# Head mixing of attention probabilities in 64x64 quarters of TensorE over pairs of tiles, with every batch written out

## The diff under test

1. The mix is done for a pair of tiles at once. In the layout the partition is now (query, head), so that the first 64 partitions hold four queries and the last 64 the other four. The mixer is 64 columns wide, and each former 128x128 by 128x128 matmul becomes four: rows in two halves of 64, which go to banks M0 and M1, and keys in two halves of 64, which go to the two halves of the partitions; each streams 64 columns.
2. VectorE makes both mixers of a pair in one reciprocal and one tensor_tensor; both banks are copied out for each pair, M0 by ScalarE and M1 by VectorE. Bank V is gone: values and project use M0, k_turn and local_values use M1.
3. There is no loop: all sixteen batches are written out, with an order of their own for the first, the fourteen in the middle and the last. The last does not prepare a following batch and has its own closing steps, and its loads for a next layer are left out. "mixers", "join" and "weigh" are now placed as steps of their own.
4. The last of the six hidden blocks (42 rows of 128) goes down in whole rows, the rows behind it being zeros in the weights.

```diff
-LAG = 2
-PB = LAG + 1
+PAIRS = TILES // 2
+PB = 3
 GR = 4
+RH = 2
+HI = RI // RH
...
+    steps = [("scores", 0), ("scores", 1)]
+    for m in range(PAIRS):
+        steps += [("scores", n) for n in (2 * m + 2,) if n < TILES] + [("mix", m)]
+        steps += [("scores", n) for n in (2 * m + 3,) if n < TILES]
+    return steps
...
+    for c in range(CHUNKS):
+        steps += [("values", c)] + [("project", c // 2)] * (c % 2)
+    return steps
...
+        steps += [("join", l, t) for t in range(TW)] + [("weigh", l, u) for u in range(TW * QUADS)]
...
+ORDER = """
+expand.0 part.0 expand.1 part.1 bound qkv.0.0 scores.0 expand.2 join.0.0 scores.1 qkv.0.1 q_turn.0.0 join.0.1 part.2
...
+FIRST_ORDER = """
+expand.0 part.0 expand.1 part.1 expand.2 qkv.0.0 part.2 join.0.0 expand.3 scores.0 scores.1 qkv.0.1 q_turn.0.0
...
+LAST_ORDER = """
+expand.0 part.0 expand.1 part.1 expand.2 bound qkv.0.0 scores.0 part.2 join.0.0 expand.3 scores.1 qkv.0.1 part.3
...
+def program():
+
+    end = [("end", *step) for step in BEHIND]
+    assert sorted(step_order()) == sorted(first_order()) == sorted(batch_steps())
+    assert sorted(last_order() + AHEAD) == sorted(batch_steps() + end)
+    steps = [(step, 0) for step in AHEAD]
+    for b in range(B - 1):
+        steps += [(step, b + (step in AHEAD)) for step in (step_order() if b else first_order()) if b or step not in BEHIND]
+    return steps + [(step[1:], B) if step[0] == "end" else (step, B - 1) for step in last_order()]
...
-        return ["M"]
-    if kind in ("values", "project", "local_values", "k_turn"):
-        return ["V"]
+        return ["M0", "M1"]
+    if kind in ("values", "project"):
+        return ["M0"]
+    if kind == "local_values":
+        return [LOCAL]
...
+        "x_turn": ["F0", "F1"], "qkv": ["F0", "F1", "F2"], "q_turn": ["F3"], "k_turn": [K_TURN],
...
+K_TURN = LOCAL = "M1"
+BANKS = ["S0", "S1", "M0", "M1", "F0", "F1", "F2", "F3"]
...
-        row_sum = sb("row_sum", [PB])
-        row_inv = sb("row_inv", [2])
+        row_sum = sb("row_sum", [4])
+        row_inv = sb("row_inv", [2, 2])
         probs = sb("probs", [PB, N])
-        mixer_n = sb("mixer_n", [2, P])
+        mixer_n = sb("mixer_n", [2, 2, GH * HI])
...
-                if step not in AHEAD:
-                    return (self.b - ago) * fillings[k] + ahead[k] + filling[step, k]
-                if self.first:
-                    return early[step, k]
-                return (self.b - ago - 1) * fillings[k] + ahead[k] + filling[step, k]
+                return filling[step, self.b - ago, k]
 
             def was_filled(self, step, k):
 
-                return not self.first or (early[step, k] > 1 if step in AHEAD else ahead[k] + filling[step, k] > 1)
+                return filling[step, self.b, k] > 1
 
             def run(self, eng, steps):
 
-                def go(list_of_steps, b, first, early=False):
-                    for step in list_of_steps:
-                        if step[0] not in steps or step in BEHIND and first:
-                            continue
-
-                        self.b, self.first = (b + 1, False) if step in AHEAD and not early else (b, first)
+                for step, b in steps_of_all:
+                    if step[0] in steps:
+                        self.b, self.first = b, b == 0
...
-        def store_mixed(eng, copy, now, n):
-
-            c, m = n // CT, n % CT
+        def store_mixed(eng, copy, now, m, r):
+
+            c, k, at = m // (CT // 2), f"M{r}", m % (CT // 2) * 2 * RI
             if now.past(c):
-                eng.wait_ge(filled["V"], now.fill(("values", (c - 1) % CHUNKS), "V", ago=not c))
-            copy(mixed[:, :, :, m * RI:(m + 1) * RI],
-                 bank["M"][:].rearrange("p (j g i) -> p j g i", j=TW, g=GH)).then_inc(emptied["M"], 1)
+                eng.wait_ge(filled["M0"], now.fill(("values", (c - 1) % CHUNKS), "M0", ago=not c))
+            eng.wait_ge(filled[k], now.fill(("mix", m), k))
+            to = mixed[:, :, :, at:at + 2 * RI].rearrange("p j g (t r i) -> p t (j g) r i", t=2, r=RH)[:, :, :, r, :]
+            copy(to, bank[k][:].rearrange("p (t c i) -> p t c i", t=2, i=HI)).then_inc(emptied[k], 1)
...
-            def mix(step, n):
-                pe.wait_ge(mixer_done, now.at(mixer_done, n + 1))
-                if now.was_filled(step, "M"):
-                    pe.wait_ge(emptied["M"], now.fill(step, "M") - 1)
-                for j in range(TW):
-                    last = mm(bank["M"][:, j * P:(j + 1) * P], probs[:, n % PB, j * P:(j + 1) * P],
-                              mixer_n[:, n % 2, :], start=True, stop=True)
-                last.then_inc(filled["M"], 1)
+            def mix(step, m):
+                pe.wait_ge(mixer_done, now.at(mixer_done, m + 1))
+                for k in banks_of(step):
+                    if now.was_filled(step, k):
+                        pe.wait_ge(emptied[k], now.fill(step, k) - 1)
+                for t in range(2):
+                    for j in range(TW):
+                        for r in range(RH):
+                            rows = slice(r * (P // RH), (r + 1) * (P // RH))
+                            at = (t * TW + j) * GH * HI
+                            for half in range(2):
+                                keys = slice(half * (P // 2), (half + 1) * (P // 2))
+                                last = mm(bank[f"M{r}"][keys, at:at + GH * HI],
+                                          probs[rows, (2 * m + t) % PB, j * P + keys.start:j * P + keys.stop],
+                                          mixer_n[rows, m % 2, t, :], start=True, stop=True)
+                            if t and j == TW - 1:
+                                last.then_inc(filled[f"M{r}"], 1)
...
-                    m = hidden_rows(i)
-                    last = mm(bank[k][:, 0:D], hidden[0:m, i, t * P:(t + 1) * P], w_2[0:m, i, :],
+                    last = mm(bank[k][:, 0:D], hidden[:, i, t * P:(t + 1) * P], w_2[:, i, :],
                               start=(i == 0), stop=(i == HC - 1))
...
+                before = (n - PB) // 2
                 if n >= PB:
-                    act.wait_ge(filled["M"], now.fill(("mix", n - PB), "M"))
+                    act.wait_ge(filled["M1"], now.fill(("mix", before), "M1"))
                 elif not now.first:
-                    act.wait_ge(filled["M"], now.fill(("mix", TILES - 1), "M", ago=1))
+                    act.wait_ge(filled["M1"], now.fill(("mix", PAIRS + before), "M1", ago=1))
+                if now.past(n // 2 - 1):
+                    act.wait_ge(inv_done, now.at(inv_done, n // 2 - 1))
                 fn(probs[:, n % PB, :], bank[k][:], ACT.Exp, bias=neg_max[:, n % 2:n % 2 + 1],
-                   accum_out=row_sum[:, n % PB:n % PB + 1]).then_inc(emptied[k], 1)
-
-            def mix(step, n):
-                if n % 2:
-                    return
-                act.wait_ge(filled["M"], now.fill(step, "M"))
-                store_mixed(act, nc.scalar.copy, now, n)
+                   accum_out=row_sum[:, n % 4:n % 4 + 1]).then_inc(emptied[k], 1)
+
+            def mix(step, m):
+                store_mixed(act, nc.scalar.copy, now, m, 0)
...
-                    rows = slice(TAIL_G, TAIL_G + TAIL)
-                    fn(gelu[0:TAIL, i % 2, :], bank[k][rows, :], ACT.Gelu, bias=b_1[l][rows, BLOCKS - 1:BLOCKS])\
+                    rows = slice(TAIL_G, P)
+                    fn(gelu[0:P - TAIL_G, i % 2, :], bank[k][rows, :], ACT.Gelu, bias=b_1[l][rows, BLOCKS - 1:BLOCKS])\
...
-            def mixers(n):
-
-                k = f"S{n % 2}"
-                dve.wait_ge(emptied[k], now.fill(("scores", n), k))
-                if now.past(n - 1):
-                    dve.wait_ge(mixer_done, now.at(mixer_done, n - 1))
-                v.reciprocal(row_inv[:, n % 2:n % 2 + 1], row_sum[:, n % PB:n % PB + 1]).then_inc(inv_done, 1)
-                if now.past(not (n < 2)):
-                    dve.wait_ge(filled["M"], now.fill(("mix", (n - 2) % TILES), "M", ago=n < 2))
-                dve.wait_ge(inv_done, now.at(inv_done, n + 1))
-                v.tensor_scalar(mixer_n[:, n % 2, :], mixer[:].rearrange("p g i -> p (g i)"),
-                                row_inv[:, n % 2:n % 2 + 1], None, ALU.mult).then_inc(mixer_done, 1)
+            def mixers(step, m):
+
+                for t in range(2):
+                    dve.wait_ge(emptied[f"S{t}"], now.fill(("scores", 2 * m + t), f"S{t}"))
+                if now.past(m - 1):
+                    dve.wait_ge(mixer_done, now.at(mixer_done, m - 1))
+                v.reciprocal(row_inv[:, m % 2, :], row_sum[:, m % 2 * 2:m % 2 * 2 + 2]).then_inc(inv_done, 1)
+                if now.past(not (m < 2)):
+                    dve.wait_ge(filled["M1"], now.fill(("mix", (m - 2) % PAIRS), "M1", ago=m < 2))
+                dve.wait_ge(inv_done, now.at(inv_done, m + 1))
+                shape = [P, 2, GH * HI]
```

(130 more changed lines are left out.)

195 lines of the change are left out of this document (95 added, 100 removed), and 9 rows, old and new, of tables (FEED_AT, GATE_AT).

## What the kernel has to compute

```python
def attention(x, Wqkv, bqkv, Wpre, Wpost, Wout, bout):     # 16 heads of 16, 512 tokens
    q, k, v = rope and split of x @ Wqkv.T + bqkv
    logits = jnp.einsum('bhid,bhjd->bhij', q, k) * SCALE
    logits = jnp.einsum('bhij,gh->bgij', logits, Wpre)
    attn = jax.nn.softmax(logits, axis=-1)
    attn = jnp.einsum('bhij,gh->bgij', attn, Wpost)
    out = jnp.einsum('bhij,bhjd->bhid', attn, v)
    return out.transpose(0, 2, 1, 3).reshape(b, n, DIM) @ Wout.T + bout

def layer(x, ...):                                         # twice: 8 heads of 64, windows of 128
    q, k, v = heads of shift_token(x) @ wqkv               # q, k: l2norm, scale, rotary
    x = x + local_attention(q, k, v) @ wo
    h = layernorm(shift_token(x)) @ w1 + b1
    a, g = jnp.split(h, 2, axis=-1)                        # 682 hidden features each
    return x + (a * gelu(g)) @ w2 + b2

xn = layernorm(x)
x + attention(xn) * silu(layer(layer(xn)))
```

## The kernel as it stood

| what | value |
|---|---|
| time, median of three runs | 5783.68 us (5781.62 to 5785.23) |
| time of the profiled execution, its span | 5776.03 us, 5774.5 us |
| PE busy, matmuls | 5549.4 us (96%), 48336 |
| PEld busy (weight loads) | 4599.6 us (80%) |
| DVE busy | 3780.9 us (65%) |
| ACT busy, POOL busy | 2649.4 us (46%), 2645.7 us (46%) |
| mean granted TensorE clock | 0.986 |
| DMA | 49 GB/s over the span |
| chain that ended last | PE 87%, issue 5%, DVE 5%, ACT 1%, POOL 1% |
| last stretch, 5700 to 5774.5 us | PE busy 49.78 of 74.50 us |

### One profiled run, no edit

One profiled execution on the slowest core, in us unless ns is written; L12 is line 12 of the kernel. 1 busy time (PEld: TensorE's weight loads), 2 busy tenths in 40 slices (PEclk: granted clock), 3 DMA queues, 4 the chain that ended last, 5 costly groups with the idle time before them and its releaser, 6 DMA issues.

```text
span 5774.5 us, 138883 instructions
## 1 busy us (share of the span) xinstructions
PE 5549.4 (96%) x48336; PEld 4599.6 (80%) x48336; DVE 3780.9 (65%) x9938; ACT 2649.4 (46%) x6527; POOL 2645.7 (46%) x2315
## 2 busy tenths in 40 slices
PE   7999999999999999999999999999999999999998
PEld 5888878788787887878878788787877878778786
DVE  6666766666766667666676666766667676566665
ACT  4444544345443454534445344454444544445443
POOL 4344444444544445444354444544444444445443
PEclk9999999999999999999999999999999999999999
DMA  2211111111101111011110110101111111111111
GB/s 73 88 61 63 37 35 56 42 63 37 60 32 56 49 42 58 28 56 49 47 54 28 56 60 36 53 28 57 59 42 58 39 39 56 42 58 43 35 56 45
DMA packets 52185, 285.49 MB, mean 49 GB/s; under 512 B 5377, under 2 KB 22785, under 8 KB 34177
## 3 DMA queue, kind: packets, MB, share of 16 engines
q1 hardware_dynamic: 40560, 258.59, 12.1%
q0 software_dynamic: 10896, 17.30, 1.6%
HBM read 255.43 MB, written 28.84 MB: 49 GB/s over the span
## 4 chain that ended last, share of the span: by engine, by line
PE 87%; issue 5%; DVE 5%; ACT 1%; POOL 1%; DVEq 0%; SPq 0%; DMA 0%; ACTq 0%; POOLq 0%
PE bank_M L621 15%; PE bank_S L611 8%; PE bank_S L613 7%; PE bank_S L612 7%; PE bank_F L805 6%; PE bank_F L561 5%; PE bank_F L562 5%; PE bank_F L563 5%; PE bank_V L637 4%; PE bank_F L694 4%; PE bank_V L725 4%; PE bank_F L737 4%; PE bank_F L709 4%; PE bank_V L644 2%; PE bank_S L561 1%
## 5 line engine op out<-in xcount | busy, mean ns | idle before, releaser
L1388 POOL TENSOR_TENSOR q_lo<-q_mix,q_hi 128x512 fp32r<-128x512 f32 x512 | 684.4, 1337 | 1613.9 <-ACT q_hi L869 1613.7
L879 ACT ACTIVATE probs<-bank_S,neg_max 128x512 f32<-128x512 f32 x1024 | 701.9, 685 | 1260.5 <-DVE neg_max L1109 1258.6
L621 PEld LDWEIGHTS bank_M<-mixer_n,probs 128*128 128x128 f32 x8192 | 1048.2, 193 | 188.6 <-issue 109.8
L621 PE MATMUL bank_M<-mixer_n,probs 128*128 128x128 f32 x8192 | 1118.2, 280 | 63.7 <-ACT mixed L455 48.4
L1109 DVE TENSOR_REDUCE neg_max<-bank_S 128x1 f32<-128x512 f32 x1024 | 702.3, 686 | 567.2 <-PE bank_S L613 564.1
L611 PE MATMUL bank_S<-k_hi,q_lo 128*128 128x512 f32 x2048 | 898.4, 439 | 5.5 <-POOL q_lo L1388 5.5
L613 PE MATMUL bank_S<-k_hi,q_hi 128*128 128x512 f32 x2048 | 809.6, 395 | 0.0
L612 PE MATMUL bank_S<-k_lo,q_hi 128*128 128x512 f32 x2048 | 808.0, 395 | 0.0
L1382 POOL TENSOR_TENSOR q_mix<-q_rope,w_pre 128x256 f32<-128x256 f32 x1024 | 644.0, 657 | 57.6 <-POOL q_rope L1371 2.4
L932 ACT ACTIVATE l_probs<-l_probs,l_least 128x256 f32<-128x256 f32 (+1 forms) x1024 | 480.5, 471 | 264.4 <-DVE l_least L1198 264.3
L1414 POOL TENSOR_TENSOR l_probs<-l_probs,l_inv 128x1024 f32<-128x1024 f32 (+1 forms) x256 | 430.1, 1680 | 327.2 <-DVE l_inv L1218 327.2
(11 more groups left out here) (143 smaller groups left out, 10210.9 us busy)
## 6 DMA issues: line engine op xcount, KB each, us to landing
w_qkv_hi<-split_qkv SPq DMA_DIRECT2D x31, 1536.0 KB, 6.9
w_qkv_lo<-split_qkv SPq DMA_DIRECT2D x31, 1536.0 KB, 6.6
w_hi<-split SPq DMA_DIRECT2D x31, 1408.0 KB, 6.0
w_lo<-split SPq DMA_DIRECT2D x30, 1408.0 KB, 7.0
w<-in_w SPq DMA_DIRECT2D x33, 768.0 KB, 4.3
w_o<-in_w_o SPq DMA_DIRECT2D x33, 512.0 KB, 5.3
x_in<-in_x_next POOLq DMA_DIRECT2D x17, 512.0 KB, 3.9
out_y<-in_x_next SPq DMA_DIRECT2D x16, 512.0 KB, 7.5
```

Of the source, the lines that this page charges most:

```text
L621: last = mm(bank["M"][:, j * P:(j + 1) * P], probs[:, n % PB, j * P:(j + 1) * P], mixer_n[:, n % 2, :], start=True, stop=True)
L879: fn(probs[:, n % PB, :], bank[k][:], ACT.Exp, bias=neg_max[:, n % 2:n % 2 + 1], accum_out=row_sum[:, n % PB:n % PB + 1]).then_inc(emptied ...
L1388: g.tensor_tensor(q_lo[:, c % QB], q_mix[:], q_hi[:, c % QB].bitcast(F32), ALU.subtract)\
```

## Timing with the edit

Faster: a run takes 7.1% less time than it did.

The changed kernel takes 5372.8 us (median, 5364.8 to 5381.1) against 5782.65 us for the kernel before in the same comparison: ratio 0.9293, 95% interval 0.9277 to 0.9309, so 410 us less. The forecast was 5250 us, and 5140 to 5390 as range.

What follows compares the result with a forecast made beforehand. The prediction took TensorE to bound the kernel, busy for 5549 of 5774.5 us. About 640 us of savings against 110 us of new waits: 5784 - 640 + 110 gives 5250 us, 8 in 10 between 5140 and 5390.

Steps and rivals of the forecast that it cites:

- Quarters overlap, a record costs about 16.5 ns: In the mix on TensorE: quarters of the array run side by side, so each of 32768 records costs 16.5 ns.
- The mix falls from 1118 us to 540 plus 90, 490 us saved: TensorE's mix: 1118 us before; 540 us of quarter records plus about 90 us of passages after; 490 us saved.
- The term for after, 630 us: TensorE's mix in quarter form: 540 us for its records plus about 90 us for passages into and out of it.
- Passing into and out of the quarter form costs 0.18 us a pair: At the mix's edges on TensorE: 0.18 us for each of 512 pairs, an estimate from local_scores, about 90 us.
- The short block of down is worth 28 us: In down on TensorE: the short block costs 348 ns a record against 237, so whole rows save 28 us.
- The loop's waits are 56 us: At TensorE: unlooped batches lose the issue waits of 2 us in each batch, 56 us saved.
- The last batch saves 20 us, ScalarE's wait of 48 us goes, and 110 us of new waits come: No next-batch preparation saves about 20 us; the mix's batch-end wait, 48 us, mostly goes; shared banks and less filler add 110.

## Review

### Why the prediction was right in direction and range and 123 us too low

**The main cause.** TensorE bounds the kernel before and after (96% and 95% busy), and the mix of probabilities in 64x64 quarters gives most of what was saved: with the mix alone put back on the full array the changed kernel took 5686.4 us instead of 5372.8, so 314 of the 410 us are the quarters'. It needs four quarters at work at once: with the same matmuls ordered quarter after quarter the kernel took 6509.75 us. And it needs both sides of each matmul halved: with 64 rows by all 128 keys it took 5772.4 us, no faster than the kernel before, although two halves ran side by side. A place of the array comes round in 112 ns with 128 keys loaded, whether 128 columns stream or 64, and in 58 ns with 64 keys and 64 columns.

The Trainium skill, "TensorE: Matmul & The Clock Gate", section "LDWEIGHTS (loading the stationary operand)", says that a weight load takes a time that follows its columns and not its rows, about P/1.2 ns, 107 ns by estimate for 128 and 53 for 64. The runs here agree: 105 to 112 ns for 128 keys with 64 rows or with 128, and 58 ns for 64 keys.

**"Quarters overlap, a record costs about 16.5 ns."** Right: four of them start within 20 ns and the next four 59 ns after the first, 14.7 ns a record; with the edges of the step it is 17.4 ns from start to start. The argument for it was thinner than it looked. It took the overlap of columns from the step "values" and that of rows from "local_scores", and did not ask what paces one place of the array; the same argument would have promised the row halves a gain, and they had none.

**"The mix falls from 1118 us to 540 plus 90, 490 us saved."** This is the step that failed: the quarters were worth 314 us, and the 176 us between are more than the whole error of 123. The 1118 us were the group's busy time, 136 ns a record. Every mix's last record reaches into the time in which the next group's first is already at work, and this is counted in both groups; from start to start the mix held TensorE for 936 us, 114 ns a record. The term for after, 630 us, was right as a cost: the mix held TensorE for 571 us and the matmuls around it for 49 more, 620 in all. So a cost was subtracted from a group time. Only 936 could be taken for before, and 936 - 620 = 316 is what the busy time shows.

**"Passing into and out of the quarter form costs 0.18 us a pair."** Right in kind, too low in size, and made up for by the record's price. Outside the mix it was 95 ns a pair, 49 us; the matmul ahead of it held the array for 318 ns instead of 230. Inside, the first four records took 108 ns instead of 59 and the last one 149 instead of 38, another 160 ns. That is about 0.26 us a pair, some 130 us instead of 90, while the records at 14.7 ns come to 480 us instead of 540. The Trainium skill, "TensorEngine Tiling (Array Packing)", section "Tiling Modes", says that a change of tiling mode drains the engine; these longer distances on both sides of a change agree.

**"The short block of down is worth 28 us."** Right in kind, too low: with the 42 rows put back alone the kernel took 5423.5 us, so 51 us. The forecast compared the busy times of two groups whose records alternate; from start to start down's share alone differs by 47 us between the two kernels. The cost stands at the changes between 42 and 128 rows: the record ahead of the short block, its own two and the first behind it took 309, 320, 306 and 320 ns where the same records took 216 with whole rows, and over 128 blocks that is 50 us.

**"The loop's waits are 56 us."** Too low: the kernel before with its loop written out took 5694.6 us against 5778.1, 83 us less. The gaps between matmuls fell by 55 of it. Most of the rest is their echo: after TensorE had idled 4.4 us at one passage from a looped batch to the next, it was granted half its clock (0.50, 1.2 GHz) for the next 5 us and its matmuls stood 427 ns apart instead of 230; a stretch at half clock began at thirteen of the fourteen passages. The changed kernel does not keep all of this, as it has other "issue" waits, 38.6 us in sum where the kernel before has 59.0 and 7.5 without its loop; nearly all of them fall in runs of small matmuls, in the mix and in "values". Why TensorE gets its instructions late there was not tested.

**"The last batch saves 20 us, ScalarE's wait of 48 us goes, and 110 us of new waits come", 42 us lost in sum.** By the single edits, quarters (314), loop (83) and whole rows (51) give 448 us, while 5778.1 - 5372.8 = 405 us were saved: 43 us were given back by all the rest, good to about 5 us. That this meets the forecast's 42 is partly luck, as its parts were other ones. The new waits can be seen: the gaps between matmuls were 115 us in the kernel before without its loop and 199 us in the changed kernel with the full mix, the longest being out_proj's wait for VectorE's copy of the local values, 3 us in each of 14 batches. So they grew by 84 us, where the forecast had 110 - 48 = 62. Busy time outside the mix and down fell meanwhile by some 40 us instead of 20, and 36 us of that lie in scores (1550.1 to 1514.5): the first matmul of scores behind another step mostly holds TensorE for some 315 ns instead of 230, and the new order breaks scores up less, 714 times instead of 1008. VectorE's mixers took 153 us less, not 200, and it stayed at 69% busy. Which of the new order, the shared banks or the pairs brings each wait was not separated, and the edits were taken off different kernels, so the 43 us are a remainder and not a measurement.

With 314 for 490, 83 for 56 and 51 for 28, the forecast of 5250 us becomes 5376 us. Errors of both signs stood in it: the mix 176 us too high, the loop and down together 50 us too low. With the mix's error alone the sum would have come to 5426 us, above the range of 5140 to 5390, so that the measured time lay inside the range is in part luck.

### What to carry to other kernels

Price a matmul form by the distance from one record's start to the next, taken inside and at the edges of its steps; group busy times of a pipelined engine overlap, most of all for short steps between others. Before cutting a matmul into tiles, ask for each tile what it loads and what it streams: only if both shrink does it come round sooner, and neighbours in the order must lie in different tiles. An idle stretch of TensorE of a few microseconds can cost more than itself: a stretch at half clock began at thirteen of the fourteen passages of the loop, and at eight of the fourteen waits of 3 us in the changed kernel.

### What the runs showed of the hardware

- Float32 matmul records of a full array with 128 stationary and 128 streamed columns stand 111 to 112 ns apart; halves of 64 rows by 128 stationary and 64 streamed columns come in pairs, 112 ns a pair; quarters of 64 by 64 in fours, 59 ns for four, and 58 ns for one when its neighbours lie in the same quarter.
- With 64 stationary and 128 streamed columns a place of the array came round in 109 ns, with 32 and 64 in 56 ns.
- A block of 42 rows between blocks of 128 rows cost 391 ns, spread over the record ahead, its own two and the one behind.
- The same 32 quarter matmuls took 1.09 us in alternating and 3.34 us in tile-by-tile order.
- A 128x512 matmul ahead of a step in quarters held the array for 318 ns instead of 230; the first one of scores after a mix took 315 ns behind the full array and 338 behind quarters.
- At one passage of the loop TensorE waited 2.35 us for its next instruction, one matmul went, and then 2.02 us passed again. The second wait, of 1.7 to 2.3 us, came at all fourteen passages, the first, of 1.6 to 2.5 us, at eleven.
